# Last edge layer: logits as rows by chunk and head, and a new order of the steps

### Which function is being tuned?

```python
h = (x @ W.T).reshape(n, heads, out_dim)
a_s = jnp.sum(h * att_src, axis=-1)
a_d = jnp.sum(h * att_dst, axis=-1)
logits = jax.nn.leaky_relu(a_s[src] + a_d[dst], NEG_SLOPE)
m = jax.ops.segment_max(logits, dst, num_segments=n)
e = jnp.exp(logits - m[dst])
den = jax.ops.segment_sum(e, dst, num_segments=n)
alpha = e / (den[dst] + 1e-16)
out = jax.ops.segment_sum(alpha[:, :, None] * h[src], dst, num_segments=n)
```

### What was edited?

The logits are made on PE directly as rows, four chunks in the four groups of 32 partitions and two such sets side by side (128 x 250): for each chunk one matmul spreads the destination terms through `same`, a second adds the gathered source terms through the identity. The leaky ReLU, the two scans, their maximum and the subtraction run on these rows on DVE, the exponential on ACT, and then four transposes bring exponentials and maxima back to columns. The scans' gates (where a destination begins) are made once for all blocks in the feed-forward phase, stored to DRAM, and loaded for each block by four DMAs. PE's step begins with the logits of `cur`, and its aggregation of `prev` comes ahead of the transposes to columns. DVE weighs `prev` in two halves and then makes the maxima; the comparison that builds `same` comes after the second slot. The exponential in `gt` is now a copy by DVE.

```diff
...
@@ -1237,8 +1238,9 @@
     pw = width + 2 * heads
     cw = width // heads
     blocks = NC // CB
-    S = {n: m.sem(f"{tag}_{n}") for n in ("m", "xr", "lg", "dc", "pt", "mx", "pm", "d", "ex", "v", "agg", "r")}
+    S = {n: m.sem(f"{tag}_{n}") for n in ("z0", "m", "z", "mx", "ex", "b", "v", "agg", "r")}
     s_db = [m.sem(f"{tag}_db{b}") for b in range(2)]
+    s_gl = [m.sem(f"{tag}_gl{b}") for b in range(2)]
     s_gt = [m.gather_sem(f"{tag}_gt{g}") for g in range(GB)]
     s_st = [m.sem(f"{tag}_st{b}") for b in range(2)]
     c_dve, c_act = m.sem(f"{tag}_dve"), m.sem(f"{tag}_act")
@@ -1247,22 +1249,20 @@
             return st.enter_context(nc.sbuf_tensor(f"{tag}_{name}", shape, dt))
         gt = [sb(f"gt{g}", [P, CB, vw]) for g in range(GB)]
         dstb = [sb(f"dstb{b}", [P, CB, P], I32) for b in range(2)]
-        er = [sb(f"er{b}", [P, CB, heads]) for b in range(2)]
+        er = [sb(f"er{b}", [P, CB, 32]) for b in range(2)]
         same = [sb(f"same{g}", [P, CB, P]) for g in range(GB)]
...
         out = [sb(f"out{b}", [P, CB, pw]) for b in range(2)]
-        ps_a = st.enter_context(nc.psum_tensor(f"{tag}_pa", [P, 512], F32))
-        ps_t = st.enter_context(nc.psum_tensor(f"{tag}_pt", [128, 512], F32))
+        ps_z = st.enter_context(nc.psum_tensor(f"{tag}_pz", [128, 512], F32))
+        ps_b = st.enter_context(nc.psum_tensor(f"{tag}_pb", [P, 512], F32))
         ps_o = [st.enter_context(nc.psum_tensor(f"{tag}_po{j}", [P, 512], F32)) for j in range(2)]
         att = AttentionRows(nc, m, st, *weights)
-        MO, EO = 2 * 128, 3 * 128
+        ex_col = ps_b[:, 0:256].rearrange("p (c w) -> p c w", c=CB)[:, :, 0:heads]
+        mx_col = ps_b[:, 256:512].rearrange("p (c w) -> p c w", c=CB)[:, :, 0:heads]
+        gates_v = m.gates.rearrange("k (u q) n -> q k u n", q=4)
         dst_v = m.dst.rearrange("(k n) -> k n", n=CB * P)
         rows_v = rows.rearrange("(k c p) w -> k p c w", c=CB, p=P)
         pieces_v = pieces.rearrange("(k c p) w -> k p c w", c=CB, p=P)
@@ -1271,14 +1271,19 @@
         @block.sync
         def _(sp):
             sp.wait_ge(m.s_zero, 480)
+            sp.wait_ge(S["z0"], 4)
             with sp.Fori(0, blocks // 2) as i:
                 for b in range(2):
                     k = 2 * i + b
                     sp.wait_ge(S["m"], free(k))
                     spray(sp, dstb[b].rearrange("p c e -> p (c e)"),
                           dst_v[k].unsqueeze(0).to_broadcast([P, CB * P]), s_db[b])
-                    sp.wait_ge(S["xr"], free(k))
-                    spray(sp, er[b][:], rows_v[k], s_db[b])
+                    sp.wait_ge(S["z"], free(k))
+                    spray(sp, er[b][:, :, 0:heads], rows_v[k], s_db[b])
+                    sp.wait_ge(S["mx"], free(k))
+                    for q in range(4):
+                        sp.dma_start(gate[b][32 * q:32 * q + heads, 0:2 * P].rearrange("p (u n) -> p u n", u=2),
+                                     gates_v[q][k].unsqueeze(0).to_broadcast([heads, 2, P])).then_inc(s_gl[b], 16)
             for x in ahead:
                 x.begin(sp)
 
@@ -1318,137 +1323,115 @@
         @block.vector
         def _(dve):
             ch = Chain(dve, c_dve)
+            for b in range(2):
+                dve.memset(er[b][:], 0.0).then_inc(S["z0"], 1)
+                dve.memset(gate[b][:], -BIG).then_inc(S["z0"], 1)
             dve.sem_inc(S["m"], DEPTH)
-            dve.sem_inc(S["v"], DEPTH)
+            dve.sem_inc(S["v"], 4 * DEPTH)
             dve.sem_inc(S["mx"], DEPTH)
-            dve.sem_inc(S["lg"], DEPTH)
-            dve.sem_inc(S["d"], 2 * DEPTH)
-            ch.link(dve.memset(gate[:], -BIG))
-
-            def same_dst(x):
-
-                dve.wait_ge(s_db[x.b], 64 * x.half + 64)
-                dve.wait_ge(S["agg"], CB * free(x.k))
-                for c in range(CB):
+
+            def same_dst(x, part):
+
+                if part == 0:
+                    dve.wait_ge(s_db[x.b], 64 * x.half + 64)
+                    dve.wait_ge(S["agg"], CB * free(x.k))
+                for c in range(part * CB // 2, (part + 1) * CB // 2):
                     ins = dve.tensor_scalar(same[x.g][:, c, :], dstb[x.b][:, c, :], m.dstT[:, bass.ds(x.k * CB + c, 1)],
                                             None, ALU.is_equal)
-                ins.then_inc(S["m"], 1)
-                dve.wait_ge(S["pt"], free(x.k))
-                dve.sem_inc(m.s_pass, 1)
-                dve.tensor_copy(dcol[x.b][:], m.dstT[:, bass.ds(x.k * CB, CB)].unsqueeze(2)
-                                .to_broadcast([P, CB, heads])).then_inc(S["dc"], 1)
-
-            def logits(x):
-                dve.wait_ge(S["xr"], ready(x.k))
-                dve.wait_ge(s_gt[x.g], 16 * CB * (x.quart + 1))
-                ch.link(dve.tensor_tensor(z.rearrange("p (c h) -> p c h", c=CB),
-                                          ps_a[:, 0:hb].rearrange("p (c h) -> p c h", c=CB),
-                                          gt[x.g][:, :, width:vw], ALU.add))
-                dve.scalar_tensor_tensor(lg[x.b][:], z[:], 0.2, z[:], ALU.mult, ALU.max).then_inc(S["lg"], 1)
+                if part == 1:
+                    ins.then_inc(S["m"], 1)
 
             def maxima(x):
 
-                dve.wait_ge(S["pt"], ready(x.k))
-                ch.link(dve.tensor_copy(dr[:], ps_t[0:hb, 128:128 + P]))
-                ch.link(dve.tensor_tensor(gate[:, 1:P], dr[:, 1:P], dr[:, 0:P - 1], ALU.is_equal))
-                ch.link(dve.tensor_scalar(gate[:, 1:P], gate[:, 1:P], 2 * BIG, -BIG, ALU.mult, ALU.add))
-                ch.step(dve.tensor_tensor_scan(fwd[:], gate[:, 0:P], ps_t[0:hb, 0:P], -BIG, ALU.min, ALU.max))
-                ch.link(dve.tensor_tensor_scan(bwd[:, ::-1], gate[:, P:0:-1], ps_t[0:hb, 0:P][:, ::-1], -BIG,
+                dve.wait_ge(S["z"], ready(x.k))
+                dve.wait_ge(S["ex"], free(x.k))
+                dve.wait_ge(S["b"], free(x.k))
+                dve.wait_ge(s_gl[x.b], 64 * x.half + 64)
+                z, b = ps_z[:, 0:2 * P], x.b
+                ch.link(dve.tensor_scalar(dd[b][:], z, 0.2, None, ALU.mult))
+                ch.link(dve.tensor_tensor(lg[:], dd[b][:], z, ALU.max))
+                ch.step(dve.tensor_tensor_scan(fwd[:], gate[b][:, 0:2 * P], lg[:], -BIG, ALU.min, ALU.max))
+                ch.link(dve.tensor_tensor_scan(mx[b][:, ::-1], gate[b][:, 2 * P:0:-1], lg[:, ::-1], -BIG,
                                                ALU.min, ALU.max))
-                dve.wait_ge(S["pm"], free(x.k))
-                dve.tensor_tensor(mx[x.b][:], fwd[:], bwd[:], ALU.max).then_inc(S["mx"], 1)
-
-            def shift(x):
-                b = x.b
-                dve.wait_ge(S["pm"], ready(x.k))
-                dve.wait_ge(S["ex"], free(x.k))
-                dve.tensor_tensor(dd[b].rearrange("p c h -> p (c h)"), lg[b][:], ps_t[0:P, MO:MO + hb],
-                                  ALU.subtract).then_inc(S["d"], 1)
-                dve.wait_ge(s_st[b], 32 * x.half)
-                dve.tensor_copy(out[b][:, :, vw:pw], ps_t[0:P, MO:MO + hb].rearrange("p (c h) -> p c h", c=CB)
-                                ).then_inc(S["d"], 1)
+                ch.link(dve.tensor_tensor(mx[b][:], fwd[:], mx[b][:], ALU.max))
+                dve.tensor_tensor(dd[b][:], lg[:], mx[b][:], ALU.subtract).then_inc(S["mx"], 1)
 
             def weigh(x):
 
-                dve.wait_ge(S["ex"], ready(x.k))
-                v = gt[x.g][:, :, 0:width].rearrange("p c (h k) -> p c h k", h=heads)
-                dve.tensor_tensor(v, v, ps_t[0:P, EO:EO + hb].rearrange("p (c h) -> p c h", c=CB).unsqueeze(3)
-                                  .to_broadcast([P, CB, heads, cw]), ALU.mult).then_inc(S["v"], 1)
+                dve.wait_ge(S["b"], ready(x.k))
+                dve.wait_ge(s_st[x.b], 32 * x.half)
+                dve.tensor_copy(gt[x.g][:, :, width:vw], ex_col).then_inc(S["v"], 1)
+                for c in (slice(0, CB // 2), slice(CB // 2, CB)):
+                    v = gt[x.g][:, c, 0:width].rearrange("p c (h k) -> p c h k", h=heads)
+                    dve.tensor_tensor(v, v, ex_col[:, c].unsqueeze(3).to_broadcast([P, CB // 2, heads, cw]), ALU.mult
+                                      ).then_inc(S["v"], 1)
+                dve.tensor_copy(out[x.b][:, :, vw:pw], mx_col).then_inc(S["v"], 1)
 
             def step(prev, cur, nxt, coming, pos, early, late):
                 att.dve(dve, ch, pos, 0, early, late)
-                if cur:
-                    logits(cur)
                 if prev:
                     weigh(prev)
-                if coming:
-                    same_dst(coming)
                 if cur:
                     maxima(cur)
                 att.dve(dve, ch, pos, 1, early, late)
-                if cur:
-                    shift(cur)
+                if coming:
+                    same_dst(coming, 0)
+                    same_dst(coming, 1)
                 att.dve(dve, ch, pos, 2, early, late)
             att.dve_start(dve)
```

(100 more changed lines are left out.)

### What does the profiler show before the change?

How to read it: one execution, slowest core, us unless ns; L and a number is a source line. 1 busy time by engine, 2 the same in 40 slices (tenths; PEclk the granted TensorE clock), 3 DMA queues, 4 the chain that set the end, 5 groups by cost and what they waited for, 6 DMA issues and landing times. The chain is left out here.

```text
span 6684.3 us, 98887 instructions
## 1 busy us (share of the span) xinstructions
PE 4641.2 (69%) x24142; PEld 3467.3 (52%) x24142; DVE 4500.5 (67%) x11168; ACT 1862.2 (28%) x4782; POOL 3413.6 (51%) x2761
## 2 busy tenths in 40 slices
PE   5656666666257666665489678788888888870398
PEld 3446556555156565555278433355555555540256
DVE  6477877776367887776645456666666666657784
ACT  0222222222022232222233122234433434420122
POOL 0478888884778888884300210165655656524000
PEclk8866666666566666666599889888888988885698
DMA  8144444442244444443100100176666667634101
GB/s 290 32 104 104 103 107 104 102 107 61 52 104 104 102 108 110 101 105 71 32 1 1 29 14 0 29 174 162 169 162 166 165 166 169 161 93 103 29 0 42
DMA packets 981162, 641.20 MB, mean 96 GB/s; under 512 B 751733, under 2 KB 892309, under 8 KB 981059
## 3 DMA queue, kind: packets, MB, share of 16 engines
q1 hardware_dynamic: 467907, 260.72, 15.7%
q0 software_dynamic: 198592, 175.45, 12.6%
q10 hardware_dynamic: 314560, 203.84, 11.3%
HBM read 408.21 MB, written 228.57 MB: 95 GB/s over the span
## 5 line engine op out<-in xcount | busy, mean ns | idle before, releaser
L1000 POOL DMA_INDIRECT e_gt<-tl,srcT x1600 | 2011.7, 1257 | 510.4 <-issue 482.6
L1291 POOL DMA_INDIRECT e_gt<-th,srcT x800 | 970.5, 1213 | 1038.2 <-PE e_po L1435 434.4
L1126 PE MATMUL e_pa<-e_er,e_same 125*125 125x64 f32 x3200 | 508.5, 328 | 68.1 <-DVE e_same L1042 68.1
L1126 PEld LDWEIGHTS e_pa<-e_er,e_same 125*125 125x125 f32 x3200 | 507.6, 248 | 88.8 <-DVE e_same L1042 69.0
L1151 PE MATMUL e_po<-e_vals,e_same 125*125 125x68 f32 x3200 | 535.6, 331 | 0.0
L1151 PEld LDWEIGHTS e_po<-e_vals,e_same 125*125 125x125 f32 x3200 | 505.8, 244 | 23.8 <-issue 1.2
L648 POOL DMA_INDIRECT edge_rows<-tb_own,tb_slot x100 | 119.1, 1191 | 738.3 <-issue 646.6
L1435 PE MATMUL e_po<-e_gt,e_same 125*125 125x264 f32 x1600 | 467.4, 416 | 17.0 <-ACT e_out L1472 5.2
L1194 ACT ACTIVATE e_out<-e_po 125x272 f32<-125x272 f32 x400 | 157.5, 394 | 1059.0 <-PE e_po L1151 1053.4
L1042 DVE TENSOR_SCALAR e_same<-e_dstb,dstT 125x125 f32<-125x125 int32 x1600 | 387.6, 352 | 20.3 <-DMA e_er<-edge_rows 15.2
L2595 ACT ACTIVATE ar_fT<-ar_pf 128x500 f32<-128x500 f32 x400 | 218.4, 585 | 568.1 <-PE ar_pf L2499 565.1
(11 more groups left out here) (579 smaller groups left out, 10427.6 us busy)
## 6 DMA issues: line engine op xcount, KB each, us to landing
e_dstb<-in_dst_dram SPq DMA_DIRECT2D x300, 437.5 KB
pieces<-e_out ACTq DMA_DIRECT2D x100, 952.0 KB
pieces<-e_out ACTq DMA_DIRECT2D x200, 252.0 KB
e_er<-edge_rows SPq DMA_DIRECT2D x200, 224.0 KB
e_gt<-tl,srcT POOLq DMA_INDIRECT x1600, 3.0
edge_rows<-zero ACTq DMA_DIRECT2D x25, 1000.0 KB, 24.1
e_dstb<-in_dst_dram SPq DMA_DIRECT2D x300, 50.8 KB
e_gt<-th,srcT POOLq DMA_INDIRECT x800, 4.4
```

The source lines that it names most:

```text
L1000: pool.indirect_dma_start(out=gt[k % GB][:, c, :], out_offset=None, in_=table, in_offset=bass.IndirectOffsetOnAxis(ap=m.srcT[:, k * CB + c ...
L1126: mm = pe.matmul(ps_a[:, c * rw:(c + 1) * rw], same[x.g][:, c, :], er[x.b][:, c, :], start=True, stop=True)
L1291: pool.indirect_dma_start(out=gt[k % GB][:, c, :], out_offset=None, in_=table, in_offset=bass.IndirectOffsetOnAxis(ap=m.srcT[:, k * CB + c ...
```

### How long did it take before?

| what | before |
|---|---|
| median of 3 runs | 6737.01 us (6699.84 to 6742.81) |
| profiled execution, its time | 6686.03 us |
| its span | 6684.3 us |
| busy over the span: PE, DVE, ACT, POOL | 4641.2, 4500.5, 1862.2, 3413.6 us |
| busy from 5000 to 5500 us, inside this layer: PE, DVE, ACT, POOL | 429.43, 340.81, 201.43, 300.77 us |
| granted TensorE clock from 5000 to 5500 us | 0.90 |
| share of the DMA engines from 5000 to 5500 us | 0.69 |

### What did the forecast say?

The prediction took the stage to go at PE's pace plus PE's waits; -147 (waits) + 50 (late exponential) + 8 (masks) - 10 (less PE work) gave about -100, so 6630 us, range 6530 to 6730.

### Did it help?

The kernel after takes 6390.2 us (median of 4 runs, 6379.38 to 6395.39), the kernel before 6734.62 us beside it. The kernel before takes either about 6695 or about 6740 us from one execution to the next, so differences under some 30 us say little.

The account below looks back on a forecast made before the run.

Parts of the forecast that it names:

- PE's own work hardly moves: PE's instructions in this stage: a little less PE work after the change, put at -10 us in the sum.
- The PE work of the logits: The 32 new logits matmuls with 125 columns on PE: estimated at 1.3 to 2.5 us.
- The two waits of PE for DVE: PE idle before L1410's matmuls and L1428's transpose of the maxima: both waits vanish, 1.47 us a block, 147 us.
- The wait of 2 us in one step of four: Step with DVE's 3278 ns reciprocal: the exponential comes some 2 us late for PE, 50 us in 25 trips.
- DVE's added work: Scans and maximum on DVE double their columns, six operations replace ten: about 0.6 us more a block, mostly off the path.
- the masks: Building the masks once: adds about 8 us.
- The other side: Exponential delays the aggregation's second half 2.5 us every step: 100 us net loss, 6840 us; slower overall given 0.13.

### Why was the prediction wrong in size?

The main cause of the 344 us is the new order of PE's step, which the new layout makes possible: PE aggregates the block before, which needs DVE's weighting but nothing of this block, while DVE and ACT make this block's maxima and exponentials, so that PE's transposes find the exponentials ready (0.0 us of waiting), and in the middle of its step PE no longer waits for DVE to sum the logits. Putting only the transposes back ahead of the aggregation (and the exponential ahead of the evictions), in the new layout, gives 6738.36 us, ratio 1.0043 to the kernel before: the whole gain is gone, PE waits 187.6 / 61 = 3.1 us a block for the exponential, and the granted clock is 0.88 instead of 0.99. The new layout in that order is thus worth nothing. The order alone is worth nothing either: aggregation first in the old layout measured 1.0, with PE still waiting 1.25 us a block for DVE to sum the logits and 0.41 us for its weighting, and a clock of 0.86.

**The step that failed: that PE's own work hardly moves, put at -10 us.** PE was busy for 1381.03 us of the layer before and for 1129.59 us after, 251 us less of the 306.5 us that the layer gave; its idle time fell by 55 us. Two things make up the 251 us, both left out or too small in the sum: the clock at which the unchanged work runs, and the work of the logits.

**The clock was left out: the largest missing term by size.** In the kernel before, the granted clock of the layer was 0.89; between the levels 2.4 and 1.2 GHz (1 and 0.5) that is 22% of 1605.7 us, 353 us, at 1.2 GHz, and after, at 0.99, 26 us. Work that ran all that time would take up to (353 - 26) / 2 = 164 us less at full clock, by estimate. The same product with `wproj`, work of the other attention, shows it: 3.50 us in a trip of before, 1.89 us after. So does the spread, whose matmuls took 3.50 us after the wait of 2.96 us in that trace and 1.88 us elsewhere; the prediction priced the waits and not the slow stretches at and behind them. In the kernel after the clock was 0.99, and with its logits computed twice 1.00; every change to the order of the new kernel brought it down, to 0.95 (logits later; comparison earlier), 0.88 or 0.86. The Trainium skill, "TensorE: Matmul & The Clock Gate", section "HAM oscillation — how this bites in real kernels", says that long waits between groups of matmuls, there for a DMA, make the next group start at the lower clock. The run with the transposes first agrees: behind a wait of 5.19 us its transposes took 0.76 us at a granted clock of 0.50, against 0.38 us without a wait.

**The PE work of the logits was over-estimated.** Estimated 1.3 to 2.5 us a block, measured 0.87 us: matmuls for the four groups of 32 output rows overlap. With the transposes PE's own work fell by about 0.9 us a block (1.98 + 0.25 us for the old spread and three transposes, 0.87 + 0.44 us for the new form, by starts at full clock), 90 us, where 10 us was put. By size, 164 (clock) + 90 (work) + 55 (idle time) = 309 us accounts for the layer's 306.5 us; this is bookkeeping and not a cause for each part. Computing the logits twice in the kernel after added 87 us of PE work and cost 24 us, so in the new order most of the cheaper work is slack.

**The two waits of PE for DVE, priced at 147 us, went as forecast, but not their sum.** Both are 0.0 us after. Yet PE's idle time fell by 55 us and not by the 147 - 50 = 97 us forecast, since PE now waits elsewhere: before the aggregation 53.1 / 76 = 0.70 us a block instead of 10.0 / 68 = 0.15, and 0.27 and 0.30 us a block more before two products of the other attention. Filling the first wait with dummy transposes in the kernel before cut the idle time before the spread from 85.5 / 68 = 1.26 to 20.3 / 61 = 0.33 us a block, and the time stayed (ratio 1.001). That shows that busy filler of this kind raises neither clock nor speed; it doesn't price the wait, since the spread started no earlier for it. PE and DVE waited for each other in turn: in the kernel before DVE stood idle for 32% of the layer (520 of 1605.7 us), in waits for PE of up to 7.2 us, and then PE for DVE, up to 2.96 us. After, DVE is busy 89% of the time.

**The wait of 2 us in one step of four, priced at 50 us: about right.** In the step with the reciprocal PE waited 1.34 us for evictions behind the exponential and 0.41 us for the weighting; all waits before the aggregation grew by 0.55 us a block, 55 us in 100 blocks. DVE's added work was right: 0.6 us a block estimated, 0.67 us measured (1152.51 - 1085.58 us in 100 blocks). For the masks 8 us were put without a row behind them; 8.7 us were lost outside the layer, of which the mask operations on DVE account for 2.63 us, so that the two figures agree may be luck.

**The other side (the exponential holds up every step by 2.5 us) did not come,** but it is near: with the comparison back ahead of the maxima, and free of the wait for a load that it doesn't read, the maxima come some 1.8 us later and the time is 6523.69 us, 128 us more. The places on the engines hang together: with the logits later by one slot 114 us are lost, with the transposes first 368 us; the parts add up to more than the gain, since each of them alone already brings back a stop.

What the runs leave open is the clock. In the layer of the run with the transposes first PE was idle for 217 us more than in the kernel after and busy for 130 us more with the same instructions; the kernel before was idle for 55 us more and busy for 251 us more. So that run shows that the order is needed, and not that the kernel before lost its time by the same stop. Whether the clock rose by the shorter waits or by the new form of the logits (32 instructions of 125 columns instead of sixteen of 8) no run separates: with the waits filled it fell behind the spread's sixteen instructions in spite of only 0.35 and 0.32 us of waiting around them, but the filler was transposes alone, and no run changed the spread alone or filled the waits with ordinary matmuls.

### What carries over to other kernels?

When two engines each show idle time for the other, the price of a reordering isn't the sum of one engine's waits: here the two waits that were priced went, others grew, and most of the gain came as shorter busy time of the same engine. Ask which work that is ready can stand between a result's request and its use, as the aggregation of the block before does here, and whether the layout leaves any round trip in the middle of the step. Before an operation is moved in a pipeline, look at what its semaphore counts: the comparison lost 338 us to a load that it doesn't read. And read the granted clock of the stretches behind the waits, not only the waits.

### What was not expected of the hardware?

Thirty-two matmul instructions of 125 columns, of 270 to 279 ns each, took 0.87 us when they went to four groups of 32 output rows, less than half of the 1.88 us of sixteen instructions with 8 columns and 125 output rows. Eight, four and twenty dummy transposes in the waits of the second to fourth step of each trip left the granted clock at 0.88 (0.89 without them), although PE's busy share rose from 86 to 91%; in the kernel after, PE was busy 87% of the time at 0.99.
